# Gate logits in float32 column strips, two pieces for the last half tile, and modulation slices at two batch boundaries

## The edit

Three things. In the second part, for batches 1 to 3, the gate logits are no longer 16 float32r products (8 of the high part, 8 of the low part of h) but 8 float32 products of the undivided h, four at a time on four strips of 32 output rows; the sum over the strips is taken by the turning matmul that follows. For that h stays whole in a new buffer over old ones (hf_all, over the residual's buffer xb), so the stores of x1 get a semaphore for each tile. The last half tile of the output is computed, scaled and stored in two pieces of 256 columns. And modulation parts 1 and 2 go from the Q projections of the last batch to steps 1 to 4 of the attention at the boundaries after batches 1 and 2; their weight rows are loaded into the staging buffers and into w_q, ahead of the reload of hT, and K's steps there start at step 6, after ScalarE has copied the slices' result out of bank 0.

```diff
-        LATE_BANK = [7, 5, 5, 0]
+        LATE_BANK = [7, 0, 0, 0]
...
+        edge_rows = [t[:] for t in stage + row_q[4:] + row_q[2:4]]
...
+        def sp_edge_rows(eng, q, n):
+
+            if q == 2:
+                eng.wait_ge(s_md[1], 64)
+            for i in range(KT):
+                if i == 2:
+                    eng.wait_ge(s_proj, 6 * n + 6)
+                eng.dma_start(edge_rows[i], late_source(KT * q + i)).then_inc(s_er[i // 4], 16)
...
                 sp_groups(eng, b, lambda t: x_tile(b, t), True)
+                sp_edge_rows(eng, b, b * KV + KV - 1)
                 sp_reload(eng, b + 1)
+                eng.wait_ge(s_mm1, KT * (b + 1))
                 sp_direct_group(eng, (b + 1) * KV)
...
         K_LAST = (5, 6, 7, 9, 10, 11, 13, 14)
+        K_EDGE = (6, 7, 8, 9, 10, 11, 13, 14)
...
+                if edge and 1 <= u <= 4:
+                    if u % 2 == 1:
+                        eng.wait_ge(s_er[u // 2], 64 * edge)
+                    for i in (2 * u - 2, 2 * u - 1):
+                        pe_slice(eng, KT * edge + i, edge_rows[i])
...
+                    if k == 0 and edge:
+                        eng.wait_ge(s_mr1, edge)
...
-                    if part is not None and h == 1 and k == KT - 1:
-                        pe_part(eng, part)
...
+                if edge and s == 8:
+                    eng.wait_ge(s_mm1, KT * (edge + 1))
+                    eng.activation(part_raw, bank[LATE_BANK[edge]][:, 0:256], ACT.Copy).then_inc(s_mr1, 1)
...
+        LAST_PIECES = [slice(0, 512), slice(512, 768), slice(768, 1024)]
+        LAST_BANK = [bank[0], bank[1], bank[5]]
...
+        def h_plain(t, k):
+            return hf_all[:, k, :] if t else hf[k % 2][:]
...
+            if t == 1 and k % 2 == 0:
+                eng.wait_ge(s_x3[k // 2], 16)
...
+            if g == TILES - 1:
+                for piece in ((0,), (1, 2))[half]:
+                    cs = LAST_PIECES[piece]
+                    y = yo[i % 2][:, cs]
+                    eng.wait_ge(u_Y, 2 * g + piece + 1)
+                    eng.tensor_tensor(y, LAST_BANK[piece][:, 0:cs.stop - cs.start], gb[t % 2][:, cs], ALU.mult).then_inc(u_y, 1)
+                    eng.wait_ge(u_y, 2 * g + piece + 1)
+                    eng.tensor_tensor(y, y, x1s[t % 2][:, i, cs], ALU.add).then_inc(u_yl, 1)
+                return
...
-            eng.wait_ge(u_h2, KT * t + 4 * q + 4)
+            if t:
+                if q == 0:
+                    eng.wait_ge(u_us, QT * t)
+                    eng.wait_ge(u_gs, 16)
+                eng.wait_ge(u_aff, KT * t + 4 * q + 4)
+                for j in range(4):
+                    m = eng.matmul(bank[4][32 * j:32 * j + 32, :], g_strip[:, 4 * q + j, :], hf_all[:, 4 * q + j, :],
+                                   start=q == 0, stop=q == 1)
+                if q == 1:
+                    m.then_inc(u_G, 1)
+                    eng.wait_ge(u_h2, KT * (t + 1))
+                return
```

More of the change, by code:

```diff
@@ L71, in constants @@
         "ident": np.eye(P, dtype=np.float32),
-        "iota": np.stack([np.tile(np.arange(E, dtype=np.float32), (P, 1)), (p % E == j[:, :E]).astype(np.float32)], 1),
+        "iota": np.stack([np.tile(np.arange(E, dtype=np.float32), (P, 1)), (p % E == j[:, :E]).astype(np.float32),
+                          (p % 32 == j[:, :E]).astype(np.float32)], 1),
     }
@@ L187, in sp_store_gate, with dve_late_gate @@
                               row[32 * j:32 * j + BATCH, :]).then_inc(s_md[q], 16)
-        def dve_late_gate(eng, q, row, mabs, msgn):
-            raw = bank[LATE_BANK[q]][:, 0:256]
-            eng.wait_ge(s_mm1, KT * (q + 1))
+        def dve_late_gate(eng, q, row, mabs, msgn, raw):
+            if q == 0:
+                eng.wait_ge(s_mm1, KT)
+            else:
+                eng.wait_ge(s_mr1, q)
             v = 5 * q
@@ L250, in p0_dve @@
                 if r == 2:
-                    dve_late_gate(eng, 0, mrow[:], mabs[:], msgn[:])
+                    dve_late_gate(eng, 0, mrow[:], mabs[:], msgn[:], bank[LATE_BANK[0]][:, 0:256])
         def pe_slice(eng, i, rows):
@@ L270, in pe_late_turn @@
         def pe_late_turn(eng, q, row):
-            eng.wait_ge(s_mr1, q - 1)
+            eng.wait_ge(s_mr1, q)
             for cc in range(2):
@@ L357, in adaln_block @@
         with ExitStack() as a:
-            sb(a, "ahead_q", [P, KT, GQ * HD])
-            last_q = [sb(a, f"last_q{i}", [P, 1024]) for i in range(4)]
+            row_q = [sb(a, f"row_q{i}", [P, 1024]) for i in range(8)]
         w_q = split_pair(p1, "w_q", [P, KT, GQ * HD])
@@ L393, in adaln_block @@
         with ExitStack() as a:
+            hf_all = sb(a, "hf_all", [P, KT, SEQ])
+            g_strip = sb(a, "g_strip", [P, KT, 32])
+        with ExitStack() as a:
             lx = sb(a, "lx", [P, D])
@@ L399, in adaln_block @@
         lora = [(l_hi, l_lo), (r_hi, r_lo)]
-        part_rows = [stage[0][:], stage[1][:], lx[:]] + [t[:].bitcast(F32).rearrange("p k n -> p (k n)") for t in (l_hi, l_lo, r_hi, r_lo)] \
-            + [lf[:].rearrange("p k n -> p (k n)")]
-        last_rows = [t[:] for t in stage + last_w + last_q]
+        last_rows = [t[:] for t in stage + last_w + row_q[4:]]
+        edge_rows = [t[:] for t in stage + row_q[4:] + row_q[2:4]]
         last_row = rotated[0][:, 0:256]
-        part_row, part_abs, part_sgn = (lf[:, 2 * i:2 * i + 2, :].rearrange("p k n -> p (k n)") for i in range(3))
+        part_row, part_abs, part_sgn, part_raw = (stage[0][:, i * 256:(i + 1) * 256] for i in range(4))
         s_cst = sem("s_cst")
@@ L430, in adaln_block @@
         s_ws = [sem(f"s_ws{j}") for j in range(NC)]
-        s_dv = sem("s_dv"); s_dk = sem("s_dk"); s_do = sem("s_do"); s_vk = sem("s_vk"); s_lw = sem("s_lw"); s_l3 = [sem("s_l30"), sem("s_l31")]
+        s_dv = sem("s_dv"); s_dk = sem("s_dk"); s_do = sem("s_do"); s_vk = sem("s_vk"); s_er = [sem("s_er0"), sem("s_er1")]; s_l3 = [sem("s_l30"), sem("s_l31")]
         s_lr = [sem("s_lr0"), sem("s_lr1")]; s_rhi = sem("s_rhi"); s_rlo = sem("s_rlo"); s_rst = sem("s_rst")
@@ L578, in sp_groups @@
                 for g in range(1 + QT, KV):
[L579 to L583, removed]
+                    sp_direct_group(eng, b * KV + g)
         def x_tile(b, t):
@@ L632, in p1_sp @@
                 sp_groups(eng, b, lambda t: x_tile(b, t), True)
+                sp_edge_rows(eng, b, b * KV + KV - 1)
                 sp_reload(eng, b + 1)
+                eng.wait_ge(s_mm1, KT * (b + 1))
                 sp_direct_group(eng, (b + 1) * KV)
+                if b == 1:
+                    sp_store_gate(eng, 1, part_row)
             eng.wait_ge(s_x1, 16 * QT + 16)
+            eng.wait_ge(s_mt1, 1)
             sp_groups(eng, last, lambda t: x1_d[t * P:(t + 1) * P, :], False)
@@ L808, in adaln_block, with pe_attention @@
         K_LAST = (5, 6, 7, 9, 10, 11, 13, 14)
+        K_EDGE = (6, 7, 8, 9, 10, 11, 13, 14)
         WO_AT = (8, 10, 12, 15)
         LATE_AT = (1, 2, 3, 4, 5, 6, 7, 8)
-        def pe_attention(eng, n, k_at, k_direct, b1=None, o_direct=True, late=False):
+        def pe_attention(eng, n, k_at, k_direct, b1=None, o_direct=True, late=False, edge=None):
             for u in range(UNITS):
@@ L850, in pe_attention @@
             pe_values(eng, n, QT - 1)
[L852 to L856, removed]
         def pe_qv(eng, n, direct, tile=None, part=None):
@@ L860, in between @@
                 def between(k):
-                    if part is not None and h == 1 and k == KT - 1:
-                        pe_part(eng, part)
                     if part == 2 and h == 3 and k == 5:
-                        pe_late_turn(eng, part, part_row)
+                        pe_late_turn(eng, part, part_raw)
                 if tile is not None and h == 1:
@@ L904, in pe_boundary @@
         def pe_boundary(eng, n, b1, k_direct, o_direct):
-            pe_attention(eng, n, K_LAST, k_direct, b1, o_direct)
+            edge = b1 - 1 if b1 > 1 else None
+            pe_attention(eng, n, K_EDGE if edge else K_LAST, k_direct, b1, o_direct, edge=edge)
             for half in range(FILL, 8):
                 pe_wo(eng, n, half, o_direct)
-            pe_qv(eng, n + 1, True)
+            pe_qv(eng, n + 1, True, part=edge)
         def p1_pe(eng):
@@ L936, in pe_groups @@
                         pe_wo(eng, n - 1, half, True)
-                    pe_qv(eng, n, True, part=q if q < 3 else None)
+                    pe_qv(eng, n, True)
                 return
@@ L1007, in act_project_split, with act_project @@
             eng.wait_ge(s_hst, 32 * (tile + 1))
-        def act_project(eng, n, batch_done=None, tile=None, part=None, pair=None):
+        def act_project(eng, n, batch_done=None, tile=None, pair=None):
             act_rope(eng, n, 0, False)
@@ L1014, in act_project @@
             for r in range(1, 1 + GQ):
-                if part == 2 and r == 3:
-                    eng.wait_ge(s_mm1, KT * (part + 1))
```

(85 more changed lines are left out.)

## What the kernel has to compute

```python
mod = (_silu(c) @ wmod).reshape(4, 6, 1, 1024)
sa, ca, ga, sb, cb, gb = (mod[:, i] for i in range(6))
ga = (2 * (ga >= 0) - 1) * jnp.maximum(jnp.abs(ga), 0.25)
gb = (2 * (gb >= 0) - 1) * jnp.maximum(jnp.abs(gb), 0.25)
h = _layernorm(x) * (1 + ca) + sa
x = x + ga * attention(h, wq, wk, wv, wo)      # 32 query heads, 8 key heads, window 256, rotary
h = _layernorm(x) * (1 + cb) + sb
gate_probs = softmax(h @ gate_w.T)             # 8 experts
weights, sel = top_k(gate_probs, 2)            # weights normalised, spread to w_full (tokens x 8)
for e in range(8):                             # rank 64
    out = out + w_full[:, e:e + 1] * (h @ lora_A[e].T @ lora_B[e].T)
x = x + gb * out
```

## Baseline

| what | value |
| --- | --- |
| time, median of 3 runs (lowest to highest) | 2604.51 us (2604.12 to 2604.67) |
| the profiled execution: its time, its span | 2602.53 us, 2600.7 us |
| PE busy | 2570.5 us, 99% of the span |
| PEld busy | 2136.2 us, 82% |
| DVE busy | 1618.2 us, 62% |
| ACT busy | 1159.0 us, 45% |
| POOL busy | 156.4 us, 6% |
| DMA | 498.67 MB, mean 192 GB/s |
| chain that ended last | PE 75%, issue 17%, POOL 3%, DMA 2%, DVE 2%, ACT 1% |

### Its profile

One profiled execution on the slowest core, in us unless ns is written; L12 is line 12 of the kernel. 1 busy time (PEld: TensorE's weight loads), 2 busy tenths in 40 slices (PEclk: granted clock), 3 DMA queues, 4 the chain that ended last, 5 costly groups with the idle time before them and its releaser, 6 DMA issues.

```text
span 2600.7 us, 39843 instructions
## 1 busy us (share of the span) xinstructions
PE 2570.5 (99%) x12757; PEld 2136.2 (82%) x12757; DVE 1618.2 (62%) x4329; ACT 1159.0 (45%) x2581; POOL 156.4 (6%) x82
## 2 busy tenths in 40 slices
PE   7999999999999999999999999999999999999999
PEld 4888888888888888888888888888888888887887
DVE  7677776666666665556666665556666665556543
ACT  4556665553445443333445443333444443335441
POOL 0211112220000000000000000000000000000121
PEclk9999999999999999999999999999999999999999
DMA  8756676648445453347444554347454555546221
GB/s 339 279 217 229 242 267 242 238 159 345 176 144 181 177 186 138 117 149 284 170 145 161 180 183 162 120 147 273 178 202 175 203 197 224 184 169 247 97 82 57
DMA packets 156018, 498.67 MB, mean 192 GB/s; under 512 B 15056, under 2 KB 39952, under 8 KB 154384
## 3 DMA queue, kind: packets, MB, share of 16 engines
q1 hardware_dynamic: 151456, 481.18, 50.5%
q10 hardware_dynamic: 4464, 16.25, 1.6%
HBM read 375.71 MB, written 121.67 MB: 191 GB/s over the span
## 4 chain that ended last, share of the span: by engine, by line
PE 75%; issue 17%; POOL 3%; DMA 2%; DVE 2%; ACT 1%; ACTq 0%; SPq 0%; POOLq 0%; DVEq 0%
PE bank L721 23%; PE bank L723 23%; PE bank L722 23%; PE bank L793 4%; POOL w_q_lo L677 2%; DMA wm<-in_wmod 1%; POOL w_v_lo L677 1%; PE bank L1752 1%; PE bank L257 1%; PE bank L782 0%; PE bank L783 0%; DMA stage<-in_wo 0%; DMA ga_t<-mod_scratch 0%; PE bank L830 0%; PE bank L742 0%
## 5 line engine op out<-in xcount | busy, mean ns | idle before, releaser
L721 PE MATMUL bank<-w_o_hi,qo_hi 128*128 128x512 f32 x1024 | 411.0, 401 | 0.1
L721 PE MATMUL bank<-hT_hi,w_q_hi 128*128 128x512 f32 x1024 | 400.7, 391 | 0.2 <-DVE swapped L1166 0.2
L723 PE MATMUL bank<-w_o_hi,qo_lo 128*128 128x512 f32 x1024 | 400.3, 391 | 0.0
L722 PE MATMUL bank<-w_o_lo,qo_hi 128*128 128x512 f32 x1024 | 399.1, 390 | 0.0
L722 PE MATMUL bank<-hT_lo,w_q_hi 128*128 128x512 f32 x1024 | 398.5, 389 | 0.0
L723 PE MATMUL bank<-hT_hi,w_q_lo 128*128 128x512 f32 x1024 | 398.5, 389 | 0.0
L977 ACT ACTIVATE prob<-prob,nbias 128x384 f32<-128x384 f32 (+2 forms) x512 | 273.8, 535 | 125.9 <-DVE nbias L1207 115.3
L1071 ACT ACTIVATE pT_hi<-bank 128x384 fp32r<-128x384 f32 (+2 forms) x512 | 205.8, 409 | 234.7 <-PE bank L793 230.5
L1165 DVE TENSOR_TENSOR rotated<-bank,cos_t 128x512 f32<-128x512 f32 x160 | 110.6, 691 | 285.0 <-ACT swapped L960 284.4
L1237 DVE TENSOR_TENSOR pT_lo<-bank,pT_hi 128x384 fp32r<-128x384 f32 (+2 forms) x512 | 229.4, 448 | 87.5 <-ACT pT_hi L1071 73.8
L1189 DVE TENSOR_TENSOR acc<-bank,acc 128x512 f32<-128x512 f32 x256 | 173.8, 689 | 174.6 <-PE bank L723 174.6
(11 more groups left out here) (226 smaller groups left out, 4555.8 us busy)
## 6 DMA issues: line engine op xcount, KB each, us to landing
w_q_hi<-w_q_hi_scratch SPq DMA_DIRECT2D x96, 512.0 KB, 8.3
w_q_lo<-w_q_lo_scratch SPq DMA_DIRECT2D x96, 512.0 KB, 8.9
w_o_hi<-w_o_hi_scratch SPq DMA_DIRECT2D x96, 512.0 KB, 7.7
w_o_lo<-w_o_lo_scratch SPq DMA_DIRECT2D x96, 512.0 KB, 8.4
stage<-in_wq SPq DMA_DIRECT2D x32, 512.0 KB, 6.8
stage<-in_wo SPq DMA_DIRECT2D x32, 512.0 KB, 5.2
w_q_hi_scratch<-w_q_hi SPq DMA_DIRECT2D x32, 512.0 KB, 6.3
w_q_lo_scratch<-w_q_lo SPq DMA_DIRECT2D x32, 512.0 KB, 7.0
```

The source lines that it names most:

```text
L721: eng.matmul(o, st[0], mv_[0], start=start, stop=False)
L722: eng.matmul(o, st[0], mv_[1], start=False, stop=False)
L723: return eng.matmul(o, st[1], mv_[0], start=False, stop=stop)
```

## On the chip

About level: a run takes 0.13% less time than it did.

| what | before | after |
| --- | --- | --- |
| median of 20 runs each | 2604.08 us (2601.67 to 2606.70) | 2600.20 us (2598.41 to 2603.10) |
| ratio | | 0.9987, 95% interval 0.9981 to 0.9993 |
| span of the profiled execution | 2600.7 us | 2598.0 us |

By the two medians the change makes the kernel 3.9 us faster; the ratio of the runs, 0.9987, stands for 3.4 us. Its interval leaves out 1 and runs from 1.8 to 4.9 us.

The account below looks back on a forecast made before the run. The prediction took TensorE, busy 99% of the span, to bound the kernel. Gate 5.4, slices 1.0 and tail 0.7 us sum to 7.1 us less: 2597.4 us, between 2594.0 and 2602.0 us.

Parts of the forecast that it names:

- The gate itself: Gate logits of batches 1 to 3: two float32 rounds, about 1.9 us in place of 3.72 us, 5.4 us saved.
- The slices: Modulation slices in attention steps 1 to 4 at two batch boundaries: fill TensorE's softmax waits, 1.0 us saved in all.
- The tail: After the last product: two VectorE operations of 0.69 us each fall to half on 256 columns, 0.7 us less.
- The danger that did not come: At both boundaries: K's steps wait 5 us for hT behind 4 MB of rows, making the time 2607.5 us.

## Looking back

### Why the prediction was right or wrong

**The main cause.** The kernel is 3.9 us faster (2604.08 to 2600.20 us) because the gate logits of three batches take 1.86 us each on TensorE in place of 3.72 us. With the gate part alone the kernel took 2601.33 us beside 2605.19 us, 3.9 us less, as much as the whole change. In the timelines the gate gives 4.5 us net, the moved slices lose 1.4 us and the tail gives 0.7 us. What makes the gate cheap is that four float32 products run side by side on four strips of 32 output rows: the same eight products in one strip took 6.99 us, 3.8 times as long, and the kernel 2616.93 us. The Trainium skill, "TensorEngine Tiling (Array Packing)", section "Theoretical Speedup", gives up to 4 times for a dimension of 32 or less; the trace agrees.

**The gate itself: right in kind and size.** Forecast were 5.4 us, 1.8 us a batch: two rounds at 0.87 us, twice the cost of a slice of 256 columns, and 0.15 us for the change of kind. In the trace the gate stretches the distance between its neighbours by 1.95 us, where the forecast had 1.9 us. Three batches gave 5.76 us, 1.92 us each, 0.14 us of it behind the gate, mostly in the turning of the logits, which the forecast did not have.

**What the gate gives back: missing from the forecast.** The prediction called all of the gate's gain "on the path". Before batch 3 TensorE now waits 1.07 us for the normalised input, and 1.26 us of the gain go there. The load behind it stands in its queue behind the output of batch 1, so it did not move up with the gate of batch 2, and it also took 0.8 us longer from issue to use. The wait is 1.07 us with the gate alone, 0.73 us in the changed kernel with some VectorE work put one step earlier, and absent in every kernel whose gate is not faster than before.

**The slices: the step that failed.** The prediction said that moving 16 slices of the modulation vectors from two projections to two batch boundaries saves nothing by itself, that there they would fill waits for the softmax worth up to 2.0 us, and, less some risks, counted 1.0 us saved. In the profile the move cost 1.4 us: the two boundaries grew by 5.2 and 4.5 us, and the two groups of the last batch that lost the slices shrank by 8.3 us together. With the slices alone the timeline lost 1.6 us (2607.03 us beside 2605.19 us, ratio 1.0007 with an interval that holds 1).

- The filling came, about in the size that was counted. At the first boundary the waits of 0.36 us for VectorE's probabilities and 0.21 us for ScalarE are gone, and filled gaps gave back about 1.1 us. But a slice does not cost 0.43 us in both places: four pairs between other products cost 4.4 us (1.09 us each), and the block of eight cost 3.7 us. The attention at the two boundaries became 3.3 and 3.5 us longer, 6.8 us against the 8.3 us that the last batch saved. Had it ended there, the move would have saved 1.5 us.
- What turned it into a loss lies behind the attention: 1.9 us at the first boundary and 1.0 us at the second. The prediction followed the slices on TensorE and not the work on VectorE that their result sets off. At the first boundary six operations of together 1.9 us now stand right ahead of the first softmax of the next group, and TensorE waits 1.61 us for it. Put one rotary step earlier, into time in which VectorE waits for ScalarE, the wait was gone, the group 1.8 us shorter, and the kernel took 2598.68 us beside 2605.19 us. In that kernel the moved slices come out even (0.2 us saved in the timeline). The kernel before had the same six operations ahead of a softmax too, in a group of the last batch, and its TensorE stood only about 0.3 us there; why the same place costs so much more at the boundary is not shown. At the second boundary TensorE waits 0.37 us for the softmax; no run took that wait apart.

**The tail: right in size, by two misses that cancel.** Forecast were 0.7 us, from two VectorE operations that fall to half; measured are 0.7 us in the profile. The operations fell from 0.69 to 0.42 us each, so they give only 0.5 us; the end of the last operation to the end of the span, which the forecast did not count, gives 0.3 us, and TensorE takes 0.1 us more. No run has the tail alone.

**The danger that did not come.** The forecast named 4 MB of weight rows ahead of the reload of hT, the transposed input of the next batch, as the way to a slower kernel. DMA moved 396 GB/s in the 10 us at the first boundary, and in all TensorE waited 0.2 us for a row and never for hT.

**The sum.** Forecast were 7.1 us less. The profile adds up to 5.76 us of the gate, less 1.26 us of the new wait, less 1.4 us of the slices, plus 0.7 us of the tail: 3.8 us, and the medians say 3.9 us. Of the 3.3 us that are missing from the forecast's sum, 2.4 us are the slices (1.0 us won was forecast, 1.4 us lost was measured) and 0.9 us the gate with its new wait. The range, 2594.0 to 2602.0 us, held 2600.20 us because it was wide enough for both; the chances leaned the wrong way, with 0.71 on a gain of over 0.2% and 0.23 on one within 0.2%, which is what came.

### What to carry to other kernels

A small product whose output has 32 rows or less can be packed into column strips: plain float32 at 0.87 us a product, four at a time, beats the sixteen float32r products of a split into high and low parts (1.86 against 3.72 us here), and the sum over strips can ride on a transposing product that is there anyway. When work is moved into gaps of the engine that bounds the kernel, follow what its result sets off on the other engines, and look where in their order it comes: 1.9 us of VectorE work cost 1.8 us ahead of a softmax and next to nothing one step earlier. And what is won on the bounding engine shortens the slack of every load that hangs on something else; find the next one that will be late.

### What the runs showed of the hardware that was not expected

- Two slices that stand alone cost more than two in a block. A pair of float32 slices between float32r scores and a float32 transpose costs 1.09 us, while one slice in a block adds 0.43 us. Of the 1.09 us, 0.21 us lie between the last score and the first slice, where 0.12 us is the distance without slices, and about 0.1 us lies behind the last slice. Whether this comes from the number format, from the strips of 32 output rows or from something else about the place was not tried.
- The time of VectorE's operations does not halve with their columns: at the end of the kernel, 512 columns took 0.69 us and 256 took 0.42 us.
- TensorE takes the 24 float32r products of 256 columns of the last half tile at 0.12 us from start to start, with their 128-column weights, about the same stream time as twelve of 512 columns at 0.23 us.
